# An order of pieces for each engine in a two-half, software-pipelined block (one core)

### What does this kernel compute?

```python
h = _layernorm(x) * (1 + ca) + sa
q, k, v = h @ Wq.T, h @ Wk.T, h @ Wv.T                       # 16 heads of 16
surprise = sigmoid(relu(h @ Wm1.T + bm1) @ Wm2.T + bm2)
state = state * (1 - surprise) + surprise * (k outer v)        # scan over the sequence
y = (q . state) @ Wproj.T
x = x + ga * (y + square(relu(_rms_norm(y) @ Wfc.T)) @ Wcp.T)
h = _layernorm(x) * (1 + cb) + sb
cont = sigmoid(h @ enc_w + enc_b) @ s2c_w + s2c_b
comb = top2 weights of softmax(relu(cont @ r_w1 + r_b1) @ r_w2 + r_b2)
moe = sum over e of comb[e] * (relu(cont @ e_w1[e] + e_b1[e]) @ e_w2[e] + e_b2[e])
dec = sigmoid(sigmoid(moe @ c2s_w + c2s_b) @ dec_w + dec_b)
x = x + gb * (normalize(dec) * ln_g + ln_b)
```

### Which lines change?

The common list is replaced by four, one for each engine, and `steps` takes the list of its engine. No piece is added, taken away or changed.

```diff
-        ORDER = ["F1", "G0a", "G0b", "F2", "G1", "F3a", "F3b", "G2", "F4", "G3", "F5", "F6", "G5", "G6a", "F7",
-                 "G6b", "F8", "GQ0", "GQ1", "F9", "X0", "Y0", "X1", "Z0", "Y1", "GU0",
-                 "X2", "Z1", "Y2", "GU1", "X3", "Z2", "Y3", "GI0", "X4", "Z3", "Y4", "GI1", "GS", "X5", "Z4", "Y5", "GI2",
-                 "X6", "Z5", "Y6", "GI3", "GJ0", "X7", "Z6", "Y7", "GJ1", "G11", "Z7", "X8", "G13", "F20", "G14", "F21"]
-
-        def steps(eng, emit):
+        ORDER_PE = ["F1", "G0a", "F2", "G0b", "G1", "F3a", "G2", "F3b", "F4", "G3", "F5", "G5", "F6", "G6a", "G6b",
+                    "F7", "F8", "GQ0", "GQ1", "F9", "X0", "Y0", "X1", "GU0", "Z0", "Y1", "X2", "GU1", "Z1", "Y2",
+                    "X3", "GI0", "Z2", "Y3", "X4", "Z3", "Y4", "GI1", "GS", "X5", "GI2", "Z4", "Y5", "X6", "Z5", "Y6",
+                    "GI3", "X7", "Z6", "GJ0", "Y7", "Z7", "X8", "GJ1", "F20", "G11", "G13", "F21", "G14"]
+        ORDER_ACT = ["F1", "F2", "G0a", "G0b", "G1", "F3a", "G2", "F3b", "F4", "G3", "F5", "G5", "F6", "G6a", "G6b",
+                     "F7", "F8", "F9", "GQ0", "X0", "Y0", "X1", "GQ1", "Z0", "Y1", "X2", "GU0", "GU1", "Z1", "GI0",
+                     "Y2", "X3", "GI1", "Z2", "Y3", "X4", "Z3", "Y4", "X5", "Z4", "Y5", "X6", "GS", "Z5", "Y6", "GI2",
+                     "X7", "Z6", "GI3", "GJ0", "Y7", "GJ1", "Z7", "X8", "G11", "F20", "G13", "F21", "G14"]
+        ORDER_DVE = ["G0a", "F1", "G0b", "F2", "G1", "F3a", "F3b", "G2", "F4", "G3", "F5", "G5", "G6a", "F6", "G6b",
+                     "F7", "GQ0", "F8", "F9", "GQ1", "X0", "Y0", "X1", "Z0", "Y1", "X2", "Z1", "Y2", "X3", "Z2", "Y3",
+                     "X4", "Z3", "GU0", "GU1", "Y4", "X5", "GI0", "Z4", "GI1", "Y5", "GS", "X6", "Z5", "Y6", "X7",
+                     "GI2", "GI3", "Z6", "Y7", "GJ0", "GJ1", "Z7", "G11", "G13", "X8", "F20", "F21", "G14"]
+        ORDER_POOL = ["G0a", "F1", "G0b", "F2", "F3a", "F3b", "G1", "G2", "F4", "F5", "F6", "G3", "G5", "G6a", "F7",
+                      "G6b", "F8", "F9", "X0", "Y0", "GQ0", "X1", "Z0", "GQ1", "Y1", "GU0", "X2", "GU1", "Z1", "Y2",
+                      "GI0", "X3", "Z2", "GI1", "GS", "Y3", "X4", "Z3", "Y4", "GI2", "GI3", "X5", "Z4", "Y5", "GJ0",
+                      "X6", "Z5", "Y6", "GJ1", "G11", "X7", "Z6", "Y7", "Z7", "G13", "X8", "F20", "F21", "G14"]
+
+        def steps(order, emit):
 
             def step(ng, nf, bg, bf):
-                for part in ORDER:
+                for part in order:
...
-            steps(pe, emit)
+            steps(ORDER_PE, emit)
...
-            steps(act, emit)
+            steps(ORDER_ACT, emit)
...
-            steps(dve, emit)
+            steps(ORDER_DVE, emit)
...
-            steps(pool, emit)
+            steps(ORDER_POOL, emit)
```

### What did one profiled run look like?

One profiled execution on the slowest core, in us unless ns is written; L12 is line 12 of the kernel. 1 busy time (PEld: TensorE's weight loads), 2 busy tenths in 40 slices (PEclk: granted clock), 3 DMA queues, 4 the chain that ended last, 5 costly groups with the idle time before them and its releaser, 6 DMA issues.

```text
span 1088.6 us, 30613 instructions
## 1 busy us (share of the span) xinstructions
PE 910.3 (84%) x13648; PEld 634.7 (58%) x13696; DVE 684.7 (63%) x1208; ACT 479.7 (44%) x906; POOL 262.8 (24%) x270
## 2 busy tenths in 40 slices
PE   4845998898888998899888997899988997897585
PEld 3543755566556665667555674666556674565443
DVE  3437778457773677647774677747784677637383
ACT  1112453453455443553554443563546443553452
POOL 2400060042500551033500534013600533004100
PEclk9866998899999998899988998999989997989688
DMA  6012000001000000001000000000000000000000
GB/s 267 1 29 77 1 20 3 4 1 39 1 4 3 20 20 2 4 1 39 2 3 3 20 20 2 4 2 21 19 3 4 20 1 2 5 1 20 1 0 20
DMA packets 11044, 19.27 MB, mean 18 GB/s; under 512 B 673, under 2 KB 8993, under 8 KB 10657
## 3 DMA queue, kind: packets, MB, share of 16 engines
q1 hardware_dynamic: 10912, 17.32, 4.7%
HBM read 13.13 MB, written 4.19 MB: 16 GB/s over the span
## 4 chain that ended last, share of the span: by engine, by line
PE 54%; DVE 18%; issue 10%; ACT 9%; POOL 8%; DMA 1%; SPq 0%; POOLq 0%; DVEq 0%; ACTq 0%
PE pf L398 5%; PE pf L400 4%; PE pf L399 4%; POOL xn L1212 3%; PE pf L570 3%; PE pf L643 3%; PE pf L627 3%; PE pf L644 3%; PE pg L517 3%; PE pg L545 3%; DVE D L968 3%; PE pg L486 3%; PE pf L628 3%; PE pg L536 2%; PE pf L620 2%
## 5 line engine op out<-in xcount | busy, mean ns | idle before, releaser
L320 POOL TENSOR_TENSOR idle<-K 128x1 f32<-128x1 f32 x39 | 8.8, 226 | 736.3 <-DVE mv L1126 503.1
L398 PE MATMUL pf<-W_hi,R 128*128 128x256 f32 x384 | 130.8, 341 | 19.9 <-DVE R L1053 10.5
L1108 DVE SCALAR_TENSOR_TENSOR xn<-pf,W,h2T 128x512 f32<-128x512 f32 x128 | 91.0, 745 | 66.6 <-PE pf L644 33.3
L570 PE MATMUL pf<-y2T,W 128*128 128x512 f32 x256 | 117.7, 592 | 0.0
L831 ACT ACTIVATE R<-xn 128x512 fp32r<-128x512 f32 x128 | 80.9, 632 | 76.5 <-DVE xn L1108 69.1
L400 PE MATMUL pf<-W_hi,R 128*128 128x256 f32 x384 | 109.7, 286 | 0.0
L399 PE MATMUL pf<-W_lo,R 128*128 128x256 f32 x384 | 109.5, 285 | 0.0
L398 PEld LDWEIGHTS pf<-W_hi,R 128*128 128x128 f32 x384 | 74.4, 194 | 40.3 <-DVE R L1053 16.5
L1116 DVE SCALAR_TENSOR_TENSOR R<-xn,R 128x512 fp32r<-128x512 f32 x128 | 86.8, 692 | 4.1 <-PE pf L628 1.2
L773 ACT ACTIVATE h2T<-pf 128x512 f32<-128x512 f32 x64 | 38.3, 599 | 101.1 <-PE pf L570 85.5
L399 PEld LDWEIGHTS pf<-W_lo,R 128*128 128x128 f32 x384 | 74.4, 194 | 10.1 <-issue 10.1
(11 more groups left out here) (196 smaller groups left out, 2014.4 us busy)
## 6 DMA issues: line engine op xcount, KB each, us to landing
xin<-x SPq DMA_DIRECT2D x8, 512.0 KB, 3.8
out<-x SPq DMA_DIRECT2D x7, 512.0 KB, 2.9
y2T<-v SPq DMA_DIRECT2D x3, 512.0 KB, 4.7
W<-w SPq DMA_DIRECT2D x1, 1073.5 KB, 10.9
Qx<-s SPq DMA_DIRECT2D x1, 1024.0 KB, 7.0
BA<-a SPq DMA_DIRECT2D x1, 832.0 KB, 8.6
K<-c SPq DMA_DIRECT2D x1, 567.0 KB, 5.0
Sm<-s SPq DMA_DIRECT2D x1, 512.0 KB, 11.6
```

Source lines behind the costliest of these rows:

```text
L398: mm(out_, a, b, start=start, stop=False, skip_group_check=True)
L570: last = mm(pf[1 + m % 2][:, :], wfc[:, kk, m * P:(m + 1) * P], y2T[:, kk, :], start=(kk == 0), stop=(kk == 1))
L1108: V.scalar_tensor_tensor(whole[:, q % 2, :], pf[1 + q % 2][:, :], w("eb1")[:, q:q + 1], spc[:, e % 2, :], ALU.add, ALU.mult).then_inc(f_dv ...
```

### How fast was the old version?

| | |
|---|---|
| median of 3 runs | 1086.67 us (1083.75 to 1092.44) |
| profiled execution, its own time | 1090.38 us |
| its span | 1088.6 us |
| mean granted TensorE clock | 0.908 of full speed |
| TensorE busy | 910.3 us (84%) |
| VectorE busy | 684.7 us (63%) |
| ScalarE busy | 479.7 us (44%) |
| GpSimd busy | 262.8 us (24%) |
| chain that ended last | PE 54%, DVE 18%, issue 10%, ACT 9%, POOL 8%, DMA 1% |

### Did it help?

Change in run time: -6.6%.

The changed kernel takes 1015.96 us (1015.34 to 1017.69) against 1087.0 us: ratio 0.934, 95% interval 0.931 to 0.938. The gain of 71 us lies far outside the forecast range. The profiled execution took 1017.69 us, its span is 1015.9 us. Lines of the changed kernel are 12 higher (L398 is L410, L486 is L498).

The account below looks back on a forecast made before the run. TensorE was taken to bound the kernel, with gaps; 1.6 + 1.0 + 2 = 4.6 us a step, less 1 us for new waits, gives 3.6 x 7 = 25 us, and 1087 - 25 = 1062 us, range 1038 to 1084.

Parts of the forecast that it names:

- three gaps: TensorE's waits for decay scans, state scan and rates' splits: 1.6 + 1.0 + 2 = 4.6 us a step to be won.
- The scores waiting for the decay scans: Router and decay: G5 and G6 go ahead of F6 and F7, scans end earlier, 1.6 us a step won.
- The experts' first layer waiting behind the state scan: Experts: VectorE takes the state scan two experts later, so TensorE's wait of 1.05 us a step shrinks.
- The tail: Decoder: G13, 3.43 us, moves between F20 and F21, where G14 filled only 1.03 us; some 2 us a step won.
- Nothing on GpSimd beside the normalization at the edge: On GpSimd only the step-edge normalization was named, as staying; no gain was priced for GpSimd's list.
- The 1 us a step held back for new waits: Whole step: 1 us taken back from the 4.6 us for new waits, no place named.
- The edge: Step's edge: GpSimd's normalization stays, starts when F21 ends, takes 6.32 us for its first part, holds the next G0b.
- The way to slower that was named: Step edge: G14 on ScalarE ahead of F1's first relu, TensorE waits 3.5 us more, 1111 us; slower by over 1% 0.12.

### Why the gain was larger than forecast

The pieces that matter here: F1 and F2 are the two halves of the MLP, with its second layer (the projections) among them; F4 transposes the normalized x1, F5 and F6 are the encoder's two layers, F8 the router's second; Qx is a copy of the queries that GpSimd writes in G3; G0a takes the statistics of the next block's layer norm and G0b normalizes with them; GQ, GU, GI and GJ are groups of small matmuls of the recurrence; G13 projects its output and G14 transposes that back; F20 and F21 are the decoder.

**The main cause.** TensorE sets the pace, and the common list made it stand in some eight places of every step; four lists closed or shrank seven of them at once. A step with both halves fell from 124.4 to 114.5 us, TensorE's idle time in it from 14.1 to 7.4 us, and 7 x 9.9 us is 69 of the 71 us. No single move holds it: by TensorE's start times a step lost 2.5 us at its tail, 0.9 us in F1 and F2, 1.5 us in G2 and F4, 1.9 us in the router and 3.2 us beside the experts. Putting one place back into the changed kernel lengthened that place again: 1.5 us a step in G2 and F4 with GpSimd's Qx ahead of F5, 2.9 us in the router with the old order between F5 and F9, 3.8 us beside the experts with the old order there, and the kernel took 8.0, 31.6 and 28.8 us more. The new tail together with G0a ahead of F1, put alone into the old kernel, took 2.5 us off the tail and 0.9 us off F1 and F2, gave 1.1 us back beside the experts, and won 14 us. These four add to 82 us, some 11 more than the whole gain, so they are not fully independent.

**The mechanism named was right in the main; three sizes and one omission were not.** The prediction took three gaps, 4.6 us a step, less 1 us for new waits, hence 25 us.

- *The scores waiting for the decay scans, 1.6 us a step, 11 us in all.* The wait did vanish (11.8 us over seven steps before). But the same move also let G5 fill the wait of F6 for the encoder's splits, 6.2 us in the old kernel and 10.6 us when this order was put back, and it took away a wait of G6b, 2.8 us. The old order in this place cost 31.6 us, not 11. By the trace of its fastest execution 22 us are in the steps; the others were longer at a lower mean granted clock (0.909 to 0.912 against 0.923), and no trace shows where.
- *The experts' first layer waiting behind the state scan, 1.0 us a step, 7 us in all.* That wait fell from 7.2 to 0.9 us as said. The old order here cost 28.8 us. What was left out is in part the standstill inside GJ, in which TensorE waits for no other engine ("issue"): 12.9 us before, 3.8 us after, 13.4 us with this order put back. But most of it only moved: over all groups of small matmuls such standstills took 31.9 us before, 28.5 us after and 32.6 us with this order put back.
- *The tail, 2 us a step, 14 us in all.* The stretch lost 2.0 us in five of the seven steps and 3.5 us in two that had run at a lower clock, and the pair of moves won 14 us in the old kernel. But the prediction gave the tail a gain of its own, and it has none: alone it took 1088.2 us against 1086.1 us. It needs VectorE's G0a ahead of F1, which the prediction did not price. That the pair won the 14 us named is luck: it took 3.4 us a step off the edge and gave 1.1 us back.
- *Nothing on GpSimd beside the normalization at the edge.* In the old order GpSimd wrote Qx while VectorE normalized x1, and a piece of the latter took 0.78 in place of 0.41 us; F4 waited 6.7 us for it over seven steps. With GpSimd's old list alone this wait came back (7.1 us), and the kernel took 8 us more.
- *The 1 us a step held back for new waits.* The new waits, in F5 and F8, take 5.1 and 5.4 us over seven steps, 1.5 us a step. They were there, but the gaps not counted outweighed them.

**The step of the argument that failed** is therefore the sum: it priced three waits and put every other at nothing without a reason. The three priced waits fell from 27.7 to 0.9 us over seven steps, as forecast. Three that were not priced, in F2, F4 and F6, fell from 21.7 to 2.2 us, nearly as much again, and the granted clock rose, some 2 us a step by an estimate from its mean (0.937 to 0.951). In place of 3.6 us a step the change gave 9.9. A change that gives each engine its own order can reach any wait for another engine, so none of the list may be put at nothing unread.

**The edge.** That GpSimd's normalization of the finished block stays and holds the next G0b was right: from its start to G0b it is 13.1 us before and 13.0 us after. What the tail changes is when F1 begins against that chain. With G14 behind F21 TensorE does G14, 1.0 us, while the decoder's results are still being read out, and the normalization begins 2.45 us after F1 begins in place of 3.42. The chain's end then depends on VectorE: with G0a behind F1 GpSimd stood 2.37 us for the statistics. With the old tail and G0a first, G0b came 17.0 us after F1 in place of 16.5, F2 stood 2.0 us in place of 1.5, and the kernel took 1100.9 us.

**The way to slower that was named did not happen.** The fear was that ScalarE's work on G14's result, ahead of F1's first relu, would hold TensorE for 3.5 us more at each edge. ScalarE does copy and square G14's result there, but TensorE has the first layers of F1 in that time: the first projection starts 5.0 us after F1 begins in place of 4.75, 0.2 us later and not 3.5.

**Why the old tail cost so much in the changed kernel.** It cost 63 us with GJ0 and GJ1 next to each other and 46 us with four matmuls between them. In the second trace a step grew by 6.0 us: 2.8 us in F1 and F2, 2.5 us at the tail and 1.2 us beside the experts, less 0.4 us in the router. In the first it grew by 8.3 us: 2.8, 3.5 and 2.5 us, less 0.5 us. The 2.8 us is the other half of the pair: G0a stayed ahead of F1, which with the old tail makes F2 stand 2.0 us, and the clock fell behind it in all six of these steps. So nearly half of the 6.0 us is what a move costs when its partner is missing.

**What stays open.** No run put the tail and G0a back together. Why the clock fell behind a wait in one step and not in the next was not found, nor why some executions of one kernel, with G0a alone above all (1092.7 to 1108.6 us), ran at a lower mean clock than the traced one.

### What carries over to other kernels?

Where several in-order engines share one list, read every wait of the pacing engine per step and ask for each which independent piece could stand there; give each engine the order that its own waits want. Moves on either side of a handover belong together: the new tail alone gave nothing (1088 us), the statistics ahead of the MLP alone a loss (1101 us), and both together a gain of 14 us. A wait that names no other engine needs another remedy than a new order: here it moved from group to group and its sum hardly fell (31.9 to 28.5 us). And a cost found by putting one part back into the new kernel is not that part's gain in the old one.

### What did the runs show of the hardware?

TensorE's granted clock fell behind some waits and not behind others. In the kernel before, F2 stood 1.5 us and the stretch around it kept the full granted clock; in the kernel with G0a alone ahead of F1 it stood 2.0 us, and in the step shown the clock fell to its lower level (1.2 of 2.4 GHz) for some 3 us: matmuls that start every 0.12 us ahead of the wait start every 0.21 us behind it. The stretch view, before and then G0a alone:

```profile
621.00:628.00 7.00, 5.50 (x26) 3.24 (x25) 5.26 (x10) 1.50 (x3) 0.41 (x1) 1.00 0.21 71
```

```profile
623.00:630.00 7.00, 4.99 (x22) 3.68 (x21) 5.26 (x10) 1.63 (x3) 1.29 (x3) 0.80 0.22 76
```

It did not fall in every step with such a wait: where it fell, the last projection came 29.6 us after F1 began, where it did not, 28.1 us. Over all eleven traces it fell at this place in 21 of the 30 steps in which F2 stood 2.0 to 2.4 us, in none of the 6 with 1.5 us and in none of the 30 with 0.4 us. With 2.0 us it fell in all six steps of two kernels and in three of six of a third, so the wait alone does not decide it.

TensorE's standstills that name no other engine are waits for its instructions. The page of either kernel counts 107 transfers of 16 KB on the queue of kind "instruction":

```profile
q8 instruction: 107, 1.75, 0.7%
```

TensorE's 13648 matmuls and 13696 weight loads make about 256 instructions to a transfer. The times of the single transfers are in the traces: in all eleven, each of the 373 "issue" standstills of TensorE longer than 0.2 us ended 1.1 to 1.6 us after such a transfer landed, and each time TensorE had then begun 256 instructions for each transfer landed, and 193 or 194 more. No transfer began less than 3.2 us after the one before it, while in GJ 128 matmuls and their weight loads, 256 instructions, take some 1.9 us by an estimate (70 matmuls took 1.0 us). This fits that four matmuls between GJ's halves, some 1 us of work, did not remove the standstill, and that closing it in one group opened it in the next.

VectorE was slowed while GpSimd worked beside it: its normalization of a 128 x 256 piece takes 0.41 us alone and 0.78 us while GpSimd writes Qx. The Trainium skill says in "SBUF — State Buffer", section "SBUF: two separate sides", that the two engines share one pair of ports, and that where a VectorE operation uses it (in a two-port mode, or with two SBUF inputs against a GpSimd operation that reads SBUF) whichever starts first holds it for its whole instruction. These two rows fit that, but no run here shows whether the normalization used the shared pair.
